# Attention's loop over pairs of units written out, and the maxima placed ahead of the loads

**Profile.** The page is one execution under the profiler, slowest core; times in us unless marked ns, Lnnn a source line. Parts: engine busy times, 40 slices in busy tenths (PEclk is TensorE's granted clock), DMA queues, the critical chain, the costliest instruction groups (busy, mean ns, idle before and its releaser), DMA issues. The chain is left out here.

```text
span 1435.5 us, 25803 instructions
## 1 busy us (share of the span) xinstructions
PE 1179.2 (82%) x6290; PEld 542.2 (38%) x6291; DVE 931.9 (65%) x1927; ACT 693.8 (48%) x1419; POOL 438.3 (31%) x458
## 2 busy tenths in 40 slices
PE   5699999989998998998999998997963675999600
PEld 3133323323333332332333333322862554777500
DVE  4688777776886876876787687860747232544366
ACT  1056656655665665665665565675311121333213
POOL 4312303313133131330322313200211663555443
PEclk9589999999999999999999999998975798999855
DMA  2433041340331414214035032811448784444297
GB/s 96 100 45 69 18 90 32 48 95 11 61 79 27 68 33 70 56 27 90 28 45 101 12 61 71 251 75 40 127 125 278 226 269 153 150 149 129 92 336 248
DMA packets 103817, 146.32 MB, mean 102 GB/s; under 512 B 11840, under 2 KB 91328, under 8 KB 100672
## 3 DMA queue, kind: packets, MB, share of 16 engines
q1 hardware_dynamic: 90304, 111.96, 32.7%
q0 software_dynamic: 9216, 29.44, 5.5%
q10 hardware_dynamic: 4224, 4.19, 0.9%
HBM read 90.69 MB, written 54.60 MB: 101 GB/s over the span
## 5 line engine op out<-in xcount | busy, mean ns | idle before, releaser
L472 DVE TENSOR_REDUCE halfmax<-rowmax_ps 128x1 f32<-128x512 f32 x1024 | 635.4, 682 | 214.3 <-PE rowmax_ps L294 213.8
L437 ACT ACTIVATE probs<-scores_ps 128x512 f32<-128x512 f32 x1024 | 531.3, 608 | 355.7 <-PE scores_ps L305 324.2
L294 PE MATMUL rowmax_ps<-k_st,q_st 96*128 96x512 bf16 x1024 | 402.3, 394 | 33.4 <-DMA q_st<-parts_dram 17.1
L305 PE MATMUL scores_ps<-q_st,k_st 98*128 98x512 bf16 x1024 | 390.1, 385 | 35.3 <-ACT probs L437 25.5
L317 PE MATMUL acc_ps<-probs,v_sb 128*32 128x512 f32 x2048 | 277.2, 614 | 0.1
L305 PEld LDWEIGHTS scores_ps<-q_st,k_st 98*128 98x128 bf16 x1024 | 100.0, 98 | 298.1 <-ACT probs L437 178.2
L294 PEld LDWEIGHTS rowmax_ps<-k_st,q_st 96*128 96x128 bf16 x1024 | 100.6, 98 | 170.2 <-DVE halfmax L472 76.9
L556 POOL TENSOR_TENSOR term_c<-raw,cos_sb 128x512 f32<-128x512 f32 x31 | 39.4, 1271 | 315.7 <-DVE swapped L466 315.7
L1154 PE MATMUL gate_up_ps<-weights,rows_t 128*128 x448 | 122.0, 397 | 4.2 <-DVE rows_t L1212 2.4
L1107 POOL DMA_INDIRECT out_dram<-result,result_row x80 | 77.1, 964 | 71.2 <-ACT result L1200 33.9
L1218 DVE TENSOR_TENSOR hidden<-gate_up_ps,gate 128x128 f32<-128x128 f32 x112 | 32.7, 292 | 95.2 <-ACT gate L1186 95.2
(11 more groups left out here) (125 smaller groups left out, 1001.0 us busy)
## 6 DMA issues: line engine op xcount, KB each, us to landing
parts_dram<-part SPq DMA_DIRECT2D x192, 64.0 KB
k_st<-parts_dram SPq DMA_DIRECT2D x96, 128.0 KB, 4.6
q_st<-parts_dram SPq DMA_DIRECT2D x96, 128.0 KB, 7.6
rows_dram<-blank POOLq DMA_DIRECT2D x16, 642.5 KB, 3.7
rows<-rows_dram SPq DMA_DIRECT2D x20, 514.0 KB, 3.7
xt_sb<-in_x_t SPq DMA_DIRECT2D x9, 1024.0 KB, 6.8
to_scatter<-rows_dram SPq DMA_DIRECT2D x16, 512.0 KB, 6.1
routed<-out_dram SPq DMA_DIRECT2D x16, 512.0 KB, 8.9
```

The lines of the kernel that those rows point to most:

```text
L294: nc.tensor.matmul(rowmax_ps[r % BANKS][:, :], q_st[par][0:ROWS, qt // 4, g, qt % 4 * P:(qt % 4 + 1) * P], k_st[par][0:ROWS, g, kh * HALF: ...
L305: nc.tensor.matmul(scores_ps[i % BANKS][:, :], k_st[par][:, g, s % KT * P:(s % KT + 1) * P], q_st[par][:, s // KT, g, :], start=True, stop ...
L437: nc.scalar.activation(probs[vs % 2][:, g, :], scores_ps[(vs * HG + g) % BANKS][:, :], ACT.Exp, scale=SCALE).then_inc(probs_ready, EXP_COUNT)
L472: nc.vector.tensor_reduce(halfmax[:, qt % 4, g, kh:kh + 1], rowmax_ps[r % BANKS][:, :], AX.X, ALU.max, negate=True).then_inc(rowmax_read, 1)
```

**Starting point.**

| what | before |
|---|---|
| time, median of 3 | 1424.6 us |
| the profiled execution: its span | 1435.5 us |
| TensorE matmuls busy | 1179.2 us (82%) |
| VectorE busy | 931.9 us (65%) |
| ScalarE busy | 693.8 us (48%) |
| GpSimd busy | 438.3 us (31%) |
| TensorE busy in 700 to 780 us | 76.66 of 80 us |
| last `scores_ps` matmul in attention starts at | 970.0 us |

**Computes.**

```python
q, k = rope(q), rope(k)                      # [B, H, L, 16]
att = softmax(einsum('bhqd,bhkd->bhqk', q, k) / sqrt(16))
out = einsum('bhqk,bhkd->bhqd', att, v) @ w_proj
x = layernorm(x + out)
# experts: top 2 of sigmoid(x @ gate_w) + bias, and the shared one
routed += comb[:, e] * (silu(g_e) * u_e @ down_e)
x = layernorm(x + shared + routed)
```

**Patch.** The loop over pairs of units becomes plain code for the same fourteen units on every engine, so that unit numbers and semaphore targets are constants. In SyncE's unit, the placing of the next unit's first half of maxima stands ahead of the wait for v and of the loads of weights and x, not behind them.

```diff
         def units(engine, emit):
             emit(-1, 1, False, True, True)
-            with engine.Fori(0, UNITS // 2 - 1) as pair:
-                emit(pair * 2, 0, True, True, True)
-                emit(pair * 2 + 1, 1, True, True, True)
+            for u in range(UNITS - 2):
+                emit(u, u % 2, True, True, True)
             emit(UNITS - 2, 0, True, True, False)
             emit(UNITS - 1, 1, True, False, False)
...
                 if after:
                     write_parts(u + 2, 0)
                     write_parts(u + 2, 1)
+                if next_:
+                    place_negmax(u + 1, 1 - par, 0)
+                if after:
                     sp.wait_ge(v_ready, u + 3)
                     load_w(u + 3)
                     if par:
                         load_x((u + 3) // GROUPS % B)
-                if next_:
-                    place_negmax(u + 1, 1 - par, 0)
-                if after:
                     if this:
 
                         wait_apart(sp, (consts, 3 * 16), (scores_ready, (u + 1) * (HG * STEPS)))
```

**Forecast.** The prediction took TensorE to bound attention. Its terms, 23 us behind probs, 10 us of clock and 4 us for the maxima, made 37 us at most, cut to 33 us: 1391 us, range 1379 to 1409 us.

**After the run.** Change in run time: -3.0%.

| what | before | after |
|---|---|---|
| time, median of 4 each, run side by side | 1427.4 us | 1386.8 us |
| ratio of the times | 1 | 0.9704 (95%: 0.9665 to 0.9743) |
| the profiled execution: its span | 1435.5 us | 1390.4 us |
| TensorE matmuls busy | 1179.2 us | 1171.2 us |
| first and last `scores_ps` matmul | 77.4 and 987.7 us | 82.6 and 944.2 us |

The kernel is 3.0% faster, some 41 us. All of it comes from attention: from its first to its last matmul on `scores_ps` it takes 861.6 us and not 910.3 us (944.2 - 82.6, 987.7 - 77.4), 48.7 us less. In these two executions the start came 5.2 us later; what follows attention is the same code and took 447.8 us before and 446.2 us after.

A forecast was written before the change was run, and what follows sets the result against it.

The forecast's parts named there:

- ScalarE's six gaps go, TensorE gets 23 us back: Attention loop: written out, all six ScalarE issue gaps, 31.4 us, should go, with TensorE's 23.2 us idle behind probs.
- The gap is the cost of jumping back, the first instructions being fetched anew: ScalarE at the loop's top: refetching first instructions causes each gap, such as 5.49 us before 439.61 us; TensorE stood 3.87 us.
- The pause costs clock, some 10 us in six: TensorE after each gap: granted clock 0.66 for 5 us, losing 1.7 us each time, some 10 us for six.
- The second part of the change takes some 4 of the 9.8 us of waiting for the placed maxima: TensorE's five waits for q_st from negmax_t: moving maxima ahead of loads sharing the DMA engines saves perhaps 4 of 9.8 us.
- The way to the other side, straight code starving for instructions: Attention's straight code, fetched throughout, might stall TensorE 4 us once or twice per unit, ending near 1445 us; slower: chance 0.05.
- The sum of 33 us, 1391 us: Whole kernel: at most 37 us saved, less a few, leaving 33 us and 1391 us; chance 0.88 faster by over 0.5%.
- a few lost at the maxima's reader: Attention: waits on the maxima's reader move into the freed gaps, taking a few us off the 37 us, leaving 33 us.

**Why the prediction was right, and which of its steps were not.**

The main cause of the measured 3.0% is the hardware loop itself, on two engines. On ScalarE each of the six jumps back to the loop's top left it standing 4.5 to 6.0 us (31.4 us in all), and TensorE, which bounds attention, behind it. On SyncE the loop made each transfer's issue slower, so that a large load started late and small urgent transfers behind it landed late. With the loop written out on ScalarE alone the kernel took 0.9855 of the time of before, on ScalarE and SyncE 0.9696, on all five engines 0.9683, and with the whole change 0.9704 (1386.8 us against 1427.4 us).

- **ScalarE's six gaps go, TensorE gets 23 us back: right.** The gaps fell from 31.4 to 0.2 us, and the six waits of TensorE behind them, 21.7 us in all, went. What stays behind the exponentials, 3.8 us, is twelve waits of 0.3 to 0.5 us at the end of attention, which the kernel before had as well; five of these are in the 23 us. Writing out ScalarE's loop alone gave the same 3.8 us, so no other engine's jump had a part in it.
- **The gap is the cost of jumping back, the first instructions being fetched anew: right, but incomplete.** With ScalarE's jump moved to a place where DMA was almost idle, 2.4 us passed from the branch to the next instruction, of which 1.3 us showed as a gap, and TensorE stood 1.2 us. At the old place it was 4.9 to 6.4 us. There the fetch comes behind twelve 128 KB loads, DMA engines 99.4% busy from 434 to 436 us, and the jump was the longer the longer they stayed full (6.4 us with 3.9 us of it, 4.9 us with 1.4 us). The old place also took two instruction packets before ScalarE went on and the new one took one, so the share of the traffic in the difference is not shown. The instruction queues show the refetch: from 210 to 900 us the kernel before drew 33 packets of 8 KB, and with ScalarE alone written out only 14. The Trainium skill (Runtime: NRT & Kernel Launch, Instruction fetch mechanics) states that prefetch is sequential and that a taken branch to a target outside the held pages waits for a DMA fetch; the trace agrees, with packets of 8 KB at 435.8 and 437.4 us between ScalarE's branch at 433.5 us and its next instruction at 439.4 us.
- **The pause costs clock, some 10 us in six: right in kind, too small in size.** The forecast took the loss behind one gap, a granted clock of 0.66 for 5 us (1.7 us), for all six. Three of the six lost 3.4 us each, as 0.57 for the 8 us from 202 to 210 us, two lost 1.7 us, and one lost nothing: 13.6 us. A wait of 3.5 us for the maxima at 898 us cost another 1.7 us. Together this is the 15.5 us by which TensorE's busy time in attention fell.
- **The second part of the change takes some 4 of the 9.8 us of waiting for the placed maxima: this step was wrong, in its size and above all in its cause.** All 9.8 us went. But the new order alone gave a ratio of 1.0008 (0.9977 to 1.0039), and the loop written out with the old order already had no such wait. What removed it was SyncE's loop being written out: a transfer every 0.55 us and not every 0.75 us, so that the 1 MB load of x, just behind which the maxima land, starts 2.5 us ahead of them and not 1.1 us. With ScalarE and SyncE written out and the old order, 0.6 us of these waits was left; with ScalarE alone, 10.6 us. That the wait went in the measured change was luck as far as the forecast goes: it would have gone without the new order. The order does the same job by another way only where ScalarE's gaps are gone and SyncE still loops (0.9741 against 0.9855), and gives 3.9 us of it back as a wait for the stacks. In the change as made it adds nothing that the runs can measure.
- **The way to the other side, straight code starving for instructions: did not come.** From 210 to 900 us TensorE's written-out code drew packets of 16 KB that its loop did not, and no gap came of it. By queue, 210 to 900 us (packets, MB, share of 16 engines), the kernel after:

```profile
q8 instruction: 31, 0.51, 0.3%
q14 instruction: 27, 0.22, 0.1%
```

  The kernel before, the same stretch (the queue q8 does not appear in it at all):

```profile
q1 hardware_dynamic: 20631, 36.41, 27.9%
q14 instruction: 33, 0.27, 0.2%
```

- **The sum of 33 us, 1391 us:** the measured 41 us and 1386.8 us lie within the range. In the two profiled executions attention fell by 48.6 us (of the 45.1 us between the spans, the start gave 5.2 us back and the rest took 1.6 us less; the profiled execution before was slower than the median). Against the forecast that is 21.7 and not 23 us behind ScalarE, 13.6 and not 10 us of clock, 9.8 + 1.7 and not 4 us for the maxima, and 1.6 us gained and not a few lost at the maxima's reader (16.1 us before, 14.5 us after). So the total came out low because two terms were too small and one was taken off that did not come.

What stays open: why the looped kernels scatter by 15 us and more from one execution to the next (1424 to 1440 us beside 1383 to 1390 us for the one written out). That their gaps meet different DMA traffic each time is likely, and not shown: each kernel has one trace. Open too is where the kernel with ScalarE's jump moved lost its time: it ran at 0.9951 of before, though its traced execution had only 9.9 us of waits behind ScalarE.

**What to carry to other kernels.**

A gap with "issue" as its releaser that comes once for each turn of a hardware loop points to the jump's fetch: count the gaps against the turns, find the branch and the instruction behind it in the trace, then see what DMA does between them. Write out the loop on the engines whose rows show it; turning it back where DMA is quiet made the gap small here, but gained only 0.5%. On a queue that issues many transfers, see also how far apart the issues stand in the loop and outside; here 0.2 us each moved a 1 MB load by 1.4 us, and with it the landing of the 4 KB transfers behind it. And where two parts of a change aim at the same wait, run each alone: here one part removed both waits, and the forecast gave the credit for one of them to the other part.

**What the runs showed of the hardware.**

- ScalarE's jump back took 2.4 us from the branch to the next instruction with DMA idle (1.3 us of it as a gap), and 4.9 to 6.4 us behind stack loads (4.5 to 6.0 us as a gap). In the same kernel the jumps of the four other engines took 0.06 to 0.3 us each.
- TensorE's loop body of two units drew no 16 KB instruction packet from 210 to 900 us; written out, it drew 31. In the two runs where TensorE still looped but ScalarE or ScalarE and SyncE did not, there were 1 and 2, so these packets are TensorE's.
- Which body is fetched anew goes with its length, but not by a simple limit. A turn of the loop has 1509 recorded instructions on TensorE, 425 on ScalarE, 321 on VectorE, 156 on SyncE and 40 on GpSimd. After the change, 210 to 900 us, 31 packets of 16 KB went with 7804 instructions of TensorE and 27 of 8 KB with 3450 of the four others, so an estimate is 64 bytes for one: 97 KB a turn on TensorE, 27 KB on ScalarE, 21 KB on VectorE. The Trainium skill (Runtime: NRT & Kernel Launch, Instruction fetch mechanics) gives TensorE a store of 128 KiB and most others 32 KiB. TensorE's and VectorE's loops, which were not fetched anew, agree with that; ScalarE's 27 KB would fit by size too and was fetched at every turn, and the measurement decides.
- SyncE in its loop issued the writes of the parts every 0.75 us, with register instructions between them, and written out every 0.55 us.
- Two transfers of 4 KB, issued 1.1 and 1.7 us behind a load of 1 MB on the same queue, landed in 4.1 to 8.1 us, the second of them just after the load; the median of all such transfers was 1.7 us.
